# Graph layer: stores moved to ScalarE's DMA queue, and the order of loads at the seam changed

## The diff under test

ScalarE issues all 98 stores; the store of block m comes after the softplus of block m+3 (`STORE_LAG`), and ScalarE's loop over the node stage is unrolled. SyncE issues only loads there. The seven first blocks of agg are asked for before the five blocks of x in `work_sb`, and the pair that was asked for with those (`X_AHEAD`) goes to the loads beside block 0. Eight of the 14 blocks of x that lie in row pairs are asked for beside chunks 33, 35, ... 47 rather than behind the loop over the chunks.

```diff
+PAIRS_FROM = X_FROM + 5
+PAIRS_BESIDE = (CHUNKS - PAIRS_FROM + 1) // 2
-X_AHEAD = 1
+X_AHEAD = 0
-HELD = 6
+STORE_LAG = 3
...
             for n in range(NATURAL - 1, CHUNKS):
                 next_src(n)
...
                 if X_FROM <= n < X_FROM + XEARLY:
                     load_x(n - X_FROM)
+                if n >= PAIRS_FROM and (n - PAIRS_FROM) % 2 == 0:
+                    pair = (n - PAIRS_FROM) // 2
+                    load_x_after(XEARLY + pair, pair, None)
                 if n > NATURAL:
                     load_feats(n - 1)
...
-            for m in range(XEARLY, XEARLY + XFIRST):
+            for m in range(XEARLY + PAIRS_BESIDE, XEARLY + XFIRST):
                 load_x_after(m, m - XEARLY, None)
             sp.wait_ge(a1_ps, CHUNKS)
             sp.wait_ge(onward_sb, CHUNKS)
             sp.wait_ge(sum_ps, CHUNKS)
-            for load in x_ahead:
-                load_x_after(*load)
...
             low_final(0)
             for m in range(ASLOTS):
                 load_agg(m, m)
+            for load in x_ahead:
+                load_x_after(*load)
             for m in range(BLOCKS):
                 cut = min((low for low in LOWS if low > m + AT_CUT), default=BLOCKS)
                 more_agg(min(m + ASLOTS + 1, cut))
-                while sent <= m - min(HELD, max(0, m - BLOCKS // 2) // 6):
-                    store(sent)
-                    sent += 1
                 for load in x_beside[m]:
                     load_x_after(*load)
-            for m in range(sent, BLOCKS):
-                store(m)
...
+            def store(m):
+                new = (max(0, m * ROWS - (NODES - ROWS))) // RPP
+                act.wait_ge(added, 2 * m + 2)
+                if m >= FLIGHTS:
+                    act.wait_ge(stored[m % FLIGHTS], 16 * (m // FLIGHTS))
+                act.dma_start(block_rows(out, m)[new:P, :], x_sb[m][new:P, :]).then_inc(stored[m % FLIGHTS], 16)
+
+            for b in range(HALVES):
+                exp_2(b, b, early=b < RING)
+                if b:
+                    log_2(b - 1, b - 1)
+                m = b // 2 - STORE_LAG
+                if b % 2 and m >= 0:
+                    store(m)
             log_2(HALVES - 1, HALVES - 1)
+            for m in range(BLOCKS - STORE_LAG, BLOCKS):
+                store(m)
```

More of the change, by code:

```diff
@@ L458, in load_x @@
                 sp.dma_start(x_sb[m], block_rows(x, m)).then_inc(x_in[m % FLIGHTS], 16)
[L460 to L472, removed]
             def load_x_after(m, pair, spent):
@@ L481, in load_x_after, with load_agg @@
                 load_x(m)
-            for m in range(XEARLY, XEARLY + XFIRST):
+            sp.wait_ge(s_moved, 16)
+            for n in range(NATURAL - 1, CHUNKS):
+                next_src(n)
+                if n == X_FROM:
+                    sp.wait_ge(s_zero, 16 * (ZBLOCKS + 1))
+                if X_FROM <= n < X_FROM + XEARLY:
+                    load_x(n - X_FROM)
+                if n >= PAIRS_FROM and (n - PAIRS_FROM) % 2 == 0:
+                    pair = (n - PAIRS_FROM) // 2
+                    load_x_after(XEARLY + pair, pair, None)
+                if n > NATURAL:
+                    load_feats(n - 1)
+            load_feats(CHUNKS - 1)
+            def load_agg(m, k):
+                sp.dma_start(agg_in_sb[k], block_rows(agg, m)).then_inc(agg_in[k], 16)
+            for m in range(XEARLY + PAIRS_BESIDE, XEARLY + XFIRST):
                 load_x_after(m, m - XEARLY, None)
@@ L487, in _ @@
             sp.wait_ge(sum_ps, CHUNKS)
-            for load in x_ahead:
-                load_x_after(*load)
[L491 to L498, removed]
+            asked = ASLOTS
             def low_final(k):
```

## The program it belongs to

```python
h    = maximum(layernorm(x), 0)
Wij  = (ssp(edge_attr @ W_f1 + b_f1) @ W_f2 + b_f2) * edge_weight[:, None]
agg  = segment_sum((h @ W_in2f)[src] * Wij, dst, num_segments=100000)
out  = x + ssp(agg @ W_o1 + b_o1) @ W_o2 + b_o2
```

## The kernel as it stood

| | |
|---|---|
| time, median of 3 runs | 883.19 us (879.95 to 883.42) |
| the profiled execution | 883.84 us, span 882.1 us |
| busy: TensorE / VectorE / GpSimd / ScalarE | 82% / 73% / 68% / 59% |
| DMA | 254.00 MB, mean 288 GB/s |
| hardware queue / GpSimd's queue, share of 16 engines | 68.4% / 18.4% |
| chain that ended last | TensorE 51%, DMA 23%, VectorE 9%, ScalarE 5% |

### One profiled run, no edit

How to read it: one execution, slowest core, us unless ns; L and a number is a source line. 1 busy time by engine, 2 the same in 40 slices (tenths; PEclk the granted TensorE clock), 3 DMA queues, 4 the chain that set the end, 5 groups by cost and what they waited for, 6 DMA issues and landing times.

```text
span 882.1 us, 17130 instructions
## 1 busy us (share of the span) xinstructions
PE 721.1 (82%) x5190; PEld 621.3 (70%) x5190; DVE 639.9 (73%) x2065; ACT 520.9 (59%) x1009; POOL 602.0 (68%) x450
## 2 busy tenths in 40 slices
PE   1375799999999999999997099639875998689885
PEld 1133688888877778778875099629775898689885
DVE  7897698778878888888675067517665687669885
ACT  2443466666666655565553077518664688679884
POOL 7877777777777677888868776777756354645530
PEclk9997899999999999999999589969999899989998
DMA  6699899997346765555685899999999999999998
GB/s 173 247 373 362 310 400 405 400 407 286 106 98 124 155 144 89 88 75 85 141 249 81 243 289 351 359 358 364 357 369 418 348 418 418 418 419 419 420 419 332
DMA packets 112628, 254.00 MB, mean 288 GB/s; under 512 B 28779, under 2 KB 58985, under 8 KB 106302
## 3 DMA queue, kind: packets, MB, share of 16 engines
q1 hardware_dynamic: 78078, 227.62, 68.4%
q0 software_dynamic: 34496, 25.72, 18.4%
HBM read 135.08 MB, written 118.20 MB: 287 GB/s over the span
## 4 chain that ended last, share of the span: by engine, by line
PE 51%; DMA 23%; DVE 9%; ACT 5%; issue 5%; POOL 4%; SPq 2%; ACTq 1%; DVEq 0%; POOLq 0%
PE bank L739 16%; DMA edge_sb<-agg 15%; PE bank L765 7%; DMA agg<-rows_io,agg_idx 6%; PE bank L777 6%; PE bank L881 5%; PE bank L789 5%; POOL agg L575 4%; DVE rows_io L1167 3%; PE ps_mask L739 3%; PE bank L722 2%; PE bank L736 2%; ACT work_sb L647 2%; PE bank L751 1%; DMA edge_sb<-in_edge_attr_dram 1%
## 5 line engine op out<-in xcount | busy, mean ns | idle before, releaser
L575 POOL DMA_INDIRECT agg<-rows_io,agg_idx x196 | 304.6, 1554 | 92.2 <-issue 46.6
L1279 DVE SCALAR_TENSOR_TENSOR act<-act,bank 128x512 f32<-128x512 f32 x196 | 134.6, 687 | 140.4 <-ACT act L698 137.5
L561 POOL DMA_INDIRECT rows_io<-in_x_dram,dst_idx x196 | 190.4, 971 | 61.3 <-issue 59.4
L693 ACT ACTIVATE act<-bank,ln 128x512 f32<-128x512 f32 x196 | 134.7, 687 | 135.1 <-PE bank L881 132.8
L881 PE MATMUL bank<-ident,edge_sb 128*128 128x128 f32 x784 | 124.0, 283 | 88.4 <-DMA edge_sb<-agg 88.1
L881 PEld LDWEIGHTS bank<-ident,edge_sb 128*128 128x128 f32 x784 | 94.5, 146 | 94.8 <-DMA edge_sb<-agg 64.5
L739 PE MATMUL bank<-wo,act 128*128 128x128 f32 x1176 | 159.9, 280 | 0.2 <-DVE act L1279 0.2
L739 PEld LDWEIGHTS bank<-wo,act 128*128 128x128 f32 x1176 | 154.4, 197 | 4.0 <-issue 0.4
L698 ACT ACTIVATE act<-act,half 128x512 f32<-128x512 f32 x196 | 139.5, 712 | 0.0
L765 PE MATMUL bank<-work_sb 128*128 128x512 f32 (+3 forms) x392 | 116.9, 441 | 0.4 <-DVE work_sb L1068 0.4
L586 POOL TENSOR_TENSOR rows_io<-rows_io,bo_rows 128x1024 f32<-128x1024 f32 x29 | 68.7, 2369 | 51.3 <-DMA rows_io<-in_x_dram 50.5
(11 more groups left out here) (175 smaller groups left out, 1184.6 us busy)
## 6 DMA issues: line engine op xcount, KB each, us to landing
agg<-clear_sb SPq DMA_DIRECT2D x49, 1024.0 KB
edge_sb<-agg SPq DMA_DIRECT2D x98, 512.0 KB, 14.4
rows_io<-in_x_dram SPq DMA_DIRECT2D x62, 512.0 KB, 14.4
out_dram<-rows_io SPq DMA_DIRECT2D x61, 512.0 KB, 14.2
edge_sb<-src_padded SPq DMA_DIRECT2D x49, 256.0 KB, 4.5
clear_sb<-in_x_dram SPq DMA_DIRECT2D x21, 512.0 KB, 10.1
out_dram<-clear_sb SPq DMA_DIRECT2D x21, 512.0 KB, 14.5
work_sb<-in_x_dram SPq DMA_DIRECT2D x12, 512.0 KB, 9.4
```

Source lines behind the costliest of these rows:

```text
L561: gp.indirect_dma_start(rows_io[:, t * D : (t + 1) * D], None, x[:, :], bass.IndirectOffsetOnAxis(dst_idx[:, t : t + 1], 0)).then_inc(gath ...
L575: gp.indirect_dma_start(agg[:, :], bass.IndirectOffsetOnAxis(agg_idx[:, t : t + 1], 0), rows_io[:, t * D : (t + 1) * D], None, compute_op= ...
L693: act.activation(act2[u % RING][:, :], ps_z2[u % RING][:, :], ACT.Exp, bias=ln2[:, :]).then_inc(exp2, 1)
L1279: dve.scalar_tensor_tensor(act2[k][:, :], act2[k][:, :], LOG_CAP, ps_z2[k][:, :], ALU.min, ALU.max).then_inc(act2_sb, 1)
```

## Measured

The kernel now needs 0.65% more time.

| | before | after |
|---|---|---|
| time, median of 19 runs each | 882.46 us (879.85 to 886.54) | 888.25 us (884.12 to 891.95) |
| ratio, 95% interval | | 1.0065 (1.0055 to 1.0075) |
| the profiled execution | 883.84 us, span 882.1 us | 888.40 us, span 886.6 us |
| first block of agg asked for | 500.6 us | 487.3 us |
| last scatter-add started | 650.7 us | 681.5 us |

The change made the kernel 0.65% slower. 875 us had been forecast: the measured 888.25 us lies inside the range of 862 to 890, but on the other side of the kernel before, to which a chance of 0.22 had been given.

What follows compares the result with a forecast made beforehand. The prediction took the seam and then the DMA engines to bound the kernel: 883 - 8 (idle stretch) - 2 (thin stretch behind) + 1 (shorter store lag) = 874, and 875 us with some friction on ScalarE, range 862 to 890.

Steps and rivals of the forecast that it cites:

- a chance of 0.22: Whole kernel: the chance given to the change making it slower, against 0.58 for faster by over 0.5%.
- The first block of agg can be asked for near 484 us instead of 500.6: SyncE's queue at the seam: with agg asked for first, the node stage begins near 484 us, about 16 us sooner.
- The idle stretch at the seam can carry 3.5 MB more, worth 8 us, and 2 us come behind it: DMA engines, 480 to 500 us: 3.5 MB short of 360 GB/s, 8 us at 419 GB/s; perhaps 2 us behind.
- Behind the seam the DMA engines are at their limit and the bytes stay the same, so what the idle stretch carries is time saved, 8 us of it: Node stage: DMA engines at their limit, 419 GB/s at 800 to 850 us, so only the idle stretch's 8 us count.
- ScalarE pays 0.39 us a store and stays just inside its block: ScalarE, 800 to 850 us: 2.56 us of work plus 0.39 makes 2.95, just inside a 3.0 us block.
- The way to slower: stores held up by busy queues hold ScalarE, 893 us: ScalarE: stores hold it 1 us or more, 3.6 us a block in some 30 blocks, 18 us on; slower 0.22.
- The shorter lag of stores costs 1 us at the end: The drain, where six held stores filled it before: the shorter lag of the stores costs 1 us.
- Asking for eight row pairs early, beside the chunks, costs and gives 0 us: Loads beside the chunks: spreading eight row pairs moves bytes within a stage where they wait on nobody, 0 us.

## Looking back

### Why the prediction was wrong

The main cause is the queue that the stores moved to, and it acts in two places.

First, the stores got a DMA queue of their own beside that of the scatter-adds, which then went slower: from 500 to 600 us the kernel issued 41 of them instead of 50, and the last started at 681.5 us instead of 650.7. Some blocks of x go into row pairs, slots that come free when the scatter-adds of two chunks have landed. SyncE asks for its loads in one order, and it stood ahead of such row pairs for 152.5 us between 480 and 700 us (before, 28.2 us), with loads of agg behind them. TensorE went on with block 41, the first block behind the stand that lasted until 677.4 us, at 685.35 us, as before at 685.13. The head start of 13 us at the seam, where the edge stage gives way to the node stage, was gone.

Second, the drain, in which the last blocks are computed and stored. The stores left early and went ahead of the loads: 87 of the 98 had been issued when the last block of agg was asked for, against 84 before; that block was asked for by 855.2 us instead of 849.9, and while the last blocks were computed the DMA engines had little to do (238 GB/s from 865 to 870 us, before 418). This is where the kernel falls behind: TensorE began block 66 still 0.9 us ahead of the kernel before, and block 97 9.7 us behind it.

Each place was changed by itself in the changed kernel (888.25 us). With up to eight late stores held back and let go two for each block from block 89 on, it took 883.55 us; with the stores of blocks 0 to 39 back on SyncE, 884.56; with nothing but the last nine row pairs asked for later, 879.69. These gains overlap and are not to be added.

Step by step:

- *The first block of agg can be asked for near 484 us instead of 500.6.* Nearly: 487.3 us, 13 us sooner. The missing 3 us go to the row pairs asked for early, as far as the traces show (last point).
- *The idle stretch at the seam can carry 3.5 MB more, worth 8 us, and 2 us come behind it.* Right in kind, too large: 2.5 MB more by 520 us, or 6 us at 419 GB/s. With the seam changed alone the kernel took 880.39 us, 0.32% or 2.8 us less than before.
- *Behind the seam the DMA engines are at their limit and the bytes stay the same, so what the idle stretch carries is time saved, 8 us of it.* This is the step that failed. The engines were at their limit at 800 to 850 us, from where the figure was taken; around block 41 and at the end the node stage hangs on order, on which load may be asked for. From 650 to 700 us the changed kernel carried 334 GB/s against 386, and lost 2.6 MB, what it had won. The forecast put what the new queue takes from the scatter-adds, and what waits for them, at nothing. The new order at the seam gave -0.32% by itself, the moved stores +0.33%, and both together +0.65%.
- *ScalarE pays 0.39 us a store and stays just inside its block.* It stayed inside, and paid nothing that shows. A store's issue took 0.34 us of its queue at the median, but beside an operation and not between two: the four operations of a block took 2.66 us with a store among them (864.05 to 866.71 us after the change) and 2.66 us without one (860.98 to 863.64 us before it). What ended ScalarE's waits in the node stage was TensorE. The rows are that of ScalarE's stores out of row pairs (ns min/median/max), and two of its timeline after:

```profile
L697 ACTq DMA_DIRECT2D out_dram<-rows_io x61: 338/340/589, 542.0 to 883.0; - x61
```

```profile
864.05 0.69 ACT L685 ACTIVATE act<-bank,ln 128x512 f32<-128x512 f32 x1
864.11 0.34 ACTq L697 DMA_DIRECT2D out_dram<-rows_io  x1
```

- *The way to slower: stores held up by busy queues hold ScalarE, 893 us.* It did not come about: in the first row above the longest took 0.59 us. The kernel got slower in a way that the forecast had not named.
- *The shorter lag of stores costs 1 us at the end.* Right in kind, mis-sized: holding stores back late and releasing them two for each block gave 4.9 us. Not only the lag shrank from six blocks to three: on their own queue the stores also landed sooner, 7.1 us at the median instead of 14.5, so more of their bytes went ahead of the last loads. The stretch from 865 us shows it, before and then after:

```profile
865.00:870.00 5.00, 4.80 (x42) 4.50 (x41) 4.87 (x8) 4.48 (x7) 0.00 (x0) 1.00 1.02 418
```

```profile
865.00:870.00 5.00, 5.00 (x48) 5.00 (x46) 4.83 (x9) 4.88 (x9) 0.00 (x0) 1.00 0.59 238
```

- *Asking for eight row pairs early, beside the chunks, costs and gives 0 us.* Not tried by itself, but the traces show a cost. The last scatter-add of the 28th chunk, which the first block of agg waits for, started at 482.38 us instead of 478.90. It was as late with the seam changed alone (483.2 us), and not with the stores moved alone (479.3 us), where the pairs are asked for as before; nothing else of SyncE's order differs before that point. The two rows, before and after:

```profile
478.90 1.56 POOL L575 DMA_INDIRECT agg<-rows_io,agg_idx  x1 [0.31 <-issue]
```

```profile
482.38 1.55 POOL L567 DMA_INDIRECT agg<-rows_io,agg_idx  x1 [0.30 <-issue]
```

What stays open: with the stores on ScalarE, the new seam does not merely gain nothing, it costs some 2.8 us (a ratio of 1.0033 without it and 1.0065 with it). The traces show 1.3 us of it, the 24th row pair asked for at 677.4 instead of 676.1 us. The kernel before with its last nine row pairs asked for later was not run either, so how much of the gain of that edit is a mending of this change, and how much any version would have, isn't settled.

### What to carry to other kernels

Moving DMAs to another issuing engine can change who gets the DMA engines, as it did here, and not only who pays for the issue: list first what the other queues carry at that time and what waits for them, above all loads in one program order behind such a wait. A stage whose engines are full still turns on order at its gates and at its end: loads that feed compute should go ahead of stores, with enough stores left, and let go fast enough, to fill the engines while the last blocks are computed. A gain won at one seam is only kept if nothing later is paced by something that the seam does not move.

### What the runs showed of the hardware

What a transfer gets of the DMA engines hung on which queues were busy beside it. With the stores on SyncE's queue 48 to 50 scatter-adds were issued from 500 to 600 us, with their landing at a median of 7.3 us before, 7.4 with the new seam alone and 7.9 with the early stores back on SyncE. With the stores on ScalarE's queue it was 41 to 43, and the landing took 9.1 us at the median in the full change and 9.0 with the row pairs later. The Trainium skill, "DMA: Bandwidth & Descriptors", section "Queues, rings and completion order", says that each DMA engine goes round the queues that have work, a packet from each in turn; a third busy queue then leaves less for the scatters, and the counts here agree: from 500 to 600 us the scatter-adds' queue moved 2.68 MB instead of 3.14. The same page, section "Issuing engines are not separate DMA queues", has it that starting DMAs on several engines only saves the time of issuing them; here the stores landed after 7.1 us instead of 14.5 and 41 scatter-adds were issued instead of 50, and these measurements decide.

A store issued by ScalarE took 0.34 us of its queue at the median and 0.59 at most in the row above, while an operation of ScalarE ran beside it; a store out of row pairs issued by SyncE before took 0.39 us at the median and up to 2.88, in the one queue with the loads.
